# A new order of the products in the last half of a turn, output products in four groups, and one sum on GpSimd

## The edit

The list of products and TensorE's program are reordered from place 16 of a turn on: gate and up of tiles 8 and 9, the down products, the residual products and the turned inputs of the state space come half a step earlier, and the step-size products 1 to 3 come after the picks (`comb`) 6 and 7. The output product of the next sequence, before in two groups of two tiles, is in four groups of one tile, at places 29, 30, 30 and 31, and so is its addition to x on VectorE. The places of the instructions of VectorE, ScalarE, GpSimd and of the DMA queue that belong to them move along. The last sum of the softplus moves from VectorE to GpSimd; VectorE keeps the maximum.

```diff
-                         ("g", 9), ("up", 9), ("dt", 1), ("comb", 6), ("comb", 7), ("dt", 2), ("dt", 3)]
+                         ("g", 9), ("up", 9), ("comb", 6), ("comb", 7), ("dt", 1), ("dt", 2), ("dt", 3)]
                       + [("down", i) for i in range(NT)]
-                      + [("res", j) for j in range(NB)] + [("mxT", 0), ("mxT", 1), ("o", 0), ("o", 1)], ahead=1)
-        early = [("o", 0), ("o", 1)]
+                      + [("res", j) for j in range(NB)]
+                      + [("mxT", 0), ("mxT", 1)] + [("o", i) for i in range(NT)], ahead=1)
+        early = [("o", i) for i in range(NT)]
...
# SyncE
-                    if a and n == 13 and more(t):
+                    if a and n == 12 and more(t):
                         sp.wait_ge(pt.ready, pt.done(t, "down", NT - 1))
                         load_gated(t + 1)
-                    if a and n == 14:
+                    if a and n == 13:
                         store_x2(t)
...
# GpSimd
+            def step_sizes(seq, r, pair):
+                part = slice(2 * pair, 2 * pair + 2)
+                pool.wait_ge(soft_max, 2 * seq + pair + 1)
+                nc.gpsimd.tensor_tensor(m_dt[r][:, part, :], m_dt[r][:, part, :], xc[:, part, :], ALU.add)\
+                    .then_inc(dt_done, 1)
...
+                    if b and n in (11, 13):
+                        step_sizes(t - 1, 1 - r, (n - 11) // 2)
-                    if a and n == 13:
+                    if a and n == 12:
                         rstd(m, t)
...
# VectorE
-            def add_o(seq, k):
-                if k == 0:
+            def add_o(seq, i):
+                if i == 0:
                     dve.wait_ge(x_in, 16 * (seq + 1))
-                dve.wait_ge(pt.ready, pt.done(seq - 1, "o", k))
-                tiles = f0_x[:, 2 * k:2 * k + 2, :].rearrange("p i e -> p (i e)")
-                nc.vector.tensor_tensor(tiles, pt.psum("o", k)[:, :], tiles, ALU.add).then_inc(pt.free("o", k), 1)
+                dve.wait_ge(pt.ready, pt.done(seq - 1, "o", i))
+                nc.vector.tensor_tensor(f0_x[:, i, :], pt.psum("o", i)[:, 0:E], f0_x[:, i, :], ALU.add)\
+                    .then_inc(pt.free("o", i), 1)
...
-            def step_sizes(seq, r, pair, s):
+            def larger(seq, pair):
                 part = slice(2 * pair, 2 * pair + 2)
                 dve.wait_ge(soft_log, seq * NB + 2 * pair + 2)
                 dve.wait_ge(soft_low, 2 * seq + pair + 1)
-                s.mark(nc.vector.tensor_tensor(xc[:, part, :], xc[:, part, :], low, ALU.max))
-                s.wait()
-                nc.vector.tensor_tensor(m_dt[r][:, part, :], m_dt[r][:, part, :], xc[:, part, :], ALU.add)\
-                    .then_inc(dt_done, 1)
+                nc.vector.tensor_tensor(xc[:, part, :], xc[:, part, :], low, ALU.max).then_inc(soft_max, 1)
...
-                    if at == 1:
-                        add_o(t, 0)
-                    if at == 2:
-                        add_o(t, 1)
+                    if at in (0, 1):
+                        add_o(t, 2 * at)
+                        add_o(t, 2 * at + 1)
...
-                    for j in {8: (0,), 9: (1,), 10: (2,), 11: (3,), 12: (4,), 13: (5,), 14: (6,), 16: (7,), 18: (8,),
-                              20: (9,)}.get(at, ()):
+                    for j in {8: (0,), 9: (1,), 10: (2,), 11: (3,), 12: (4,), 13: (5,), 14: (6,), 16: (7,), 17: (8,),
+                              19: (9,)}.get(at, ()):
                         hide(t, j, d)
...
-                    for j in {14: (0,), 15: (1,), 16: (2,), 17: (3,), 18: (4,), 19: (5,), 21: (6, 7)}.get(at, ()):
+                    for j in {14: (0,), 15: (1,), 16: (2,), 17: (3,), 18: (4,), 19: (5,), 20: (6, 7)}.get(at, ()):
                         weigh_hidden(t, j)
-                    for i in {23: (0,), 24: (1,), 25: (2,), 26: (3,)}.get(at, ()):
+                    for i in {22: (0,), 23: (1,), 24: (2,), 25: (3,)}.get(at, ()):
                         add_down(t, i)
-                    if at == 26:
+                    if at == 25:
                         middle_statistics(t)
...
# ScalarE
-                    for j in {7: (0,), 8: (1,), 9: (2,), 10: (3,), 11: (4,), 12: (5,), 13: (6,), 15: (7,), 17: (8,),
-                              19: (9,)}.get(at, ()):
+                    for j in {7: (0,), 8: (1,), 9: (2,), 10: (3,), 11: (4,), 12: (5,), 13: (6,), 15: (7,), 16: (8,),
+                              18: (9,)}.get(at, ()):
                         silu(t, j)
-                    if at == 28:
+                    if at == 27:
                         pt.wait_read(act, t, "up", H0 - 1)
                         normalise(m, t)
-                    if at == 31:
+                    if at == 30:
                         for k in range(KE):
                             copy_T(m_xT[r], t, "mxT", k)
...
                 def gates(at):
-                    if at == 29:
+                    if at == 28:
                         if b:
                             act.wait_ge(dt_done, 2 * t)
                         for j in range(NB):
                             activate_res(t - 2, j)
...
# TensorE
-            def outputs(t, k):
-                if k == 0:
+            def outputs(t, i):
+                if i == 0:
                     pe.wait_ge(gated_in, 16 * (t + 2))
-                pe.wait_ge(pt.free("o", k), pt.before(t, "o", k))
-                for i in (2 * k, 2 * k + 1):
-                    out = pt.psum("o", k)[:, i % 2 * E:(i % 2 + 1) * E]
-                    for g in range(NCG):
-                        nc.tensor.matmul(out, f0_h[:, g, i * P:(i + 1) * P], o_w[:, g, :], start=(g == 0), stop=False)
-                    last = nc.tensor.matmul(out, one_row[:, :], o_b[:, :], start=False, stop=True)
-                last.then_inc(pt.ready, 1)
+                pe.wait_ge(pt.free("o", i), pt.before(t, "o", i))
+                out = pt.psum("o", i)[:, 0:E]
+                for g in range(NCG):
+                    nc.tensor.matmul(out, f0_h[:, g, i * P:(i + 1) * P], o_w[:, g, :], start=(g == 0), stop=False)
+                nc.tensor.matmul(out, one_row[:, :], o_b[:, :], start=False, stop=True).then_inc(pt.ready, 1)
...
                         run(d, ("ranks",), ranks, t)
+                        gate_ups(8)
                     if at == 17:
-                        gate_ups(8)
                         combs(4)
                     if at == 18:
                         run(b, ("dt", 0), step_size, t, 0)
                         combs(5)
+                        gate_ups(9)
                     if at == 19:
-                        gate_ups(9)
+                        combs(6, 7)
                         run(b, ("dt", 1), step_size, t, 1)
-                    if at == 20:
-                        combs(6, 7)
-                        run(b, ("dt", 2), step_size, t, 2)
-                    if at == 22:
-                        run(b, ("dt", 3), step_size, t, 3)
-                        run(a, ("down", 0), down, t, 0)
-                    if 23 <= at < 26:
-                        run(a, ("down", at - 22), down, t, at - 22)
-                    if 26 <= at < 30:
-                        run(s, ("res", at - 26), residual, t, r, at - 26)
-                    if at == 30:
+                    if at in (20, 21):
+                        run(b, ("dt", at - 18), step_size, t, at - 18)
+                    if 21 <= at < 25:
+                        run(a, ("down", at - 21), down, t, at - 21)
+                    if 25 <= at < 29:
+                        run(s, ("res", at - 25), residual, t, r, at - 25)
+                    if at == 29:
                         for k in range(KE):
                             run(a, ("mxT", k), transpose_x, m, t, t, "mxT", k)
-                        run(a and more(t), ("o", 0), outputs, t, 0)
-                    if at == 31:
-                        run(a and more(t), ("o", 1), outputs, t, 1)
+                    for i in {29: (0,), 30: (1, 2), 31: (3,)}.get(at, ()):
+                        run(a and more(t), ("o", i), outputs, t, i)
```

More of the change, by code:

```diff
@@ L874, in mixtures_and_scan @@
         soft_log = sem("soft_log")
+        soft_max = sem("soft_max")
         dt_done = sem("dt_done")
@@ L1301, in enter_statistics @@
             def enter_statistics(seq):
-                for k in range(2):
-                    pt.wait_read(dve, seq - 1, "o", k)
+                for i in range(NT):
+                    pt.wait_read(dve, seq - 1, "o", i)
                 statistics(f0, seq)
@@ L1436, in scan_inputs @@
                     if at == 23:
-                        step_sizes(t - 1, 1 - r, 0, sm)
+                        larger(t - 1, 0)
                     if at == 27:
-                        step_sizes(t - 1, 1 - r, 1, sm)
+                        larger(t - 1, 1)
                         sm.close()
@@ L1931, in _ @@
             pe.sem_inc(pt.ready, pt.total - len(early))
-            for k in range(2):
-                outputs(-1, k)
+            for i in range(NT):
```

(3 more changed lines are left out.)

## What the kernel has to compute

```python
x = x + toeplitz_attention(layernorm(x))   # ends in out = u * conv(v); out @ o_w + o_b
x = x + mixture0(layernorm(x))             # 16 routed and 2 shared experts, all computed, then weighed
x = x + state_space(layernorm(x))          # see below
x = x + mixture1(layernorm(x))             # 8 experts, the best 2 of each token

def state_space(x):                        # 512 inner features, 16 states each
    xc, res = split(x @ W_in)
    xs = silu(conv4(xc))
    dt = softplus(dt_r @ W_dt + b_dt)      # dt_r, B, C are parts of xs @ W_x
    h[t] = exp(dt[t] * A) * h[t-1] + dt[t] * B[t] * xs[t]
    y = sum over n of h * C + xs * D
    return (y * silu(res)) @ W_out
```

## Where the time went without the edit

| | before |
|---|---|
| median of 3 executions | 4733.09 us |
| the profiled execution | 4727.06 us, span 4725.3 us |
| TensorE busy | 3922.8 us (83%) |
| VectorE busy | 3165.2 us (67%) |
| ScalarE busy | 2565.2 us (54%) |
| GpSimd busy | 2130.0 us (45%) |

### One profiled run, no edit

One profiled execution on the slowest core, in us unless ns is written; L12 is line 12 of the kernel. 1 busy time (PEld: TensorE's weight loads), 2 busy tenths in 40 slices (PEclk: granted clock), 3 DMA queues, 4 the chain that ended last, 5 costly groups with the idle time before them and its releaser, 6 DMA issues. The chain is left out here.

```text
span 4725.3 us, 67105 instructions
## 1 busy us (share of the span) xinstructions
PE 3922.8 (83%) x21236; PEld 2715.7 (57%) x21236; DVE 3165.2 (67%) x5066; ACT 2565.2 (54%) x3411; POOL 2130.0 (45%) x1344
## 2 busy tenths in 40 slices
PE   5899999778888888888887888888888866479998
PEld 5776666344455455555554545555546444368887
DVE  6444444323988889888889898888888989611111
ACT  3877677414756556656566566565565644223222
POOL 2000000002456465564554655645646557468786
PEclk8999999889888888988988889888888866689999
DMA  3566567741122122221221122212212111068886
GB/s 108 130 170 168 163 169 194 227 135 54 48 66 65 50 61 61 61 57 54 70 61 54 57 65 59 57 52 70 63 52 61 41 41 43 27 190 218 221 222 166
DMA packets 320358, 464.51 MB, mean 98 GB/s; under 512 B 32505, under 2 KB 200570, under 8 KB 309610
## 3 DMA queue, kind: packets, MB, share of 16 engines
q1 hardware_dynamic: 278314, 340.14, 25.2%
q0 software_dynamic: 41664, 119.73, 9.6%
HBM read 364.32 MB, written 106.73 MB: 100 GB/s over the span
## 5 line engine op out<-in xcount | busy, mean ns | idle before, releaser
L1098 POOL TENSOR_TENSOR m_dBx<-dtx,m_B 128x1024 f32<-128x1024 f32 x512 | 1207.0, 2361 | 1224.2 <-DVE m_h L1360 1223.5
L1573 ACT ACTIVATE bank<-m_dt,A 128x512 f32<-128x512 f32 x1024 | 696.1, 689 | 1019.1 <-DVE m_h L1360 1016.5
L1360 DVE TENSOR_TENSOR_SCAN m_h<-bank,m_dBx 128x512 f32<-128x512 f32 x1024 | 1192.0, 1205 | 61.5 <-ACT bank L1573 40.4
L1808 PE MATMUL bank<-ident,m_h 128*128 128x128 f32 x4096 | 681.8, 318 | 267.2 <-DVE m_acc L1373 247.7
L1808 PEld LDWEIGHTS bank<-ident,m_h 128*128 128x128 f32 x4096 | 552.8, 164 | 510.7 <-DVE m_h L1360 180.9
L1373 DVE SCALAR_TENSOR_TENSOR m_acc<-bank,m_CT,m_acc 128x512 f32<-128x512 f32 x960 | 667.5, 736 | 226.8 <-PE bank L1808 224.6
L1702 PE MATMUL bank<-f_xT,gu_w 128*128 128x512 f32 x1280 | 635.1, 643 | 3.7 <-issue 2.0
L1702 PEld LDWEIGHTS bank<-f_xT,gu_w 128*128 128x128 f32 x1280 | 259.0, 214 | 277.6 <-issue 266.4
L592 PE MATMUL t_bank<-t_T,t_V 128*16 128x128 f32 (+3 forms) x6144 | 398.6, 280 | 0.0
L1052 POOL MEMSET half<- 128x4 f32 x1 | 0.1, 102 | 817.9 <-issue 817.9
L592 PEld LDWEIGHTS t_bank<-t_T,t_V 128*16 128x16 f32 (+3 forms) x6144 | 314.7, 118 | 83.7 <-issue 78.9
(11 more groups left out here) (220 smaller groups left out, 5937.2 us busy)
## 6 DMA issues: line engine op xcount, KB each, us to landing
m_B<-b_rows SPq DMA_DIRECT2D x256, 256.0 KB, 3.3
t_T<-pad_coefficients SPq DMA_DIRECT2D x192, 304.0 KB, 3.7
gu_w<-in_gu_w SPq DMA_DIRECT2D x160, 256.0 KB, 3.9
convolved<-t_result SPq DMA_DIRECT2D x96, 256.0 KB, 2.4
t_conv<-convolved SPq DMA_DIRECT2D x96, 256.0 KB, 3.9
gated<-t_gated SPq DMA_DIRECT2D x96, 256.0 KB, 3.7
f_h<-gated SPq DMA_DIRECT2D x16, 1536.0 KB, 9.6
out<-f_x SPq DMA_DIRECT2D x32, 512.0 KB, 4.2
```

The costliest lines, as they stand in the source:

```text
L1098: nc.gpsimd.tensor_tensor(m_dBx[:, part, :], dtx[:, part, :], m_B[:, n % 2, :].unsqueeze(1).to_broadcast([P, HALF, L]), ALU.mult)\
L1360: nc.vector.tensor_tensor_scan(m_h[n % 2][:, j, :], decay_bank[k % RING_A][:, :], m_dBx[:, j, :], 0.0, ALU.mult, ALU.add).then_inc(scanned, 1)
L1573: nc.scalar.activation(decay_bank[k % RING_A][:, :], m_dt[r][:, j, :], ACT.Exp, scale=A[:, j, n:n + 1])\
L1808: last = nc.tensor.transpose(ph.psum("h", n, i)[:, j * P:(j + 1) * P], m_h[n % 2][:, j, i * P:(i + 1) * P], ident[:, :])
```

## Forecast, written ahead of the run

VectorE was taken to set the pace in the scanning turns. Per turn 2.2 + 3 + 1 - 2 = 4.2 us, counted for 13 of 16 turns, gave 55 us, so 4678 us, range 4635 to 4728.

## Measured

New time over old: 1.0194, so slower.

| | before | after |
|---|---|---|
| median | 4731.5 us (4 executions) | 4817.17 us (4809.45 to 4823.86, 4 executions) |
| ratio to before | | 1.0194, 95% interval 1.018 to 1.0207 |
| the profiled execution | 4727.06 us, span 4725.3 us | 4809.45 us, span 4807.7 us |
| TensorE, VectorE, ScalarE, GpSimd busy | 3922.8, 3165.2, 2565.2, 2130.0 us | 3930.8, 3142.5, 2561.5, 2168.9 us |
| idle ahead of VectorE's 960 accumulations | 226.8 us | 374.1 us |

The change makes the kernel 1.94% slower, where 1.2% faster was forecast. VectorE is busy 22.7 us less, and yet the span is 82.4 us longer. The page's fifth part says where: the first fence is its line of the accumulations before, the second the same line after (busy us, mean ns, then the idle time just ahead of them and what ended most of it).

The account below looks back on a forecast made before the run.

Parts of the forecast that it names:

- VectorE sets the pace: Scanning turns: VectorE is busy in nearly every slice, stopping in a turn's last half only where TensorE or ScalarE come late.
- gate and up of tile 9 now reach ScalarE before its second step-size tile: Last half of a turn: should save about 1 us of VectorE's 1.23 us stop and the one just before it.
- The strongest way to a slower kernel: GpSimd's chain late, its two sums each delaying scan inputs or gates 3 us: about 4760 us; slower by over 0.2%: 0.12.
- The sum on GpSimd: Step sizes' second addition leaves VectorE, saving 2.45 us a turn; 0.29 us more for output additions, net 2.2 us.
- GpSimd's own price: GpSimd pays about 2.2 us per moved sum; as it idles there between scan inputs, nothing is counted.
- The output products in four groups: End of a turn: blocks of one, two, one tile over three half-steps; 3 of VectorE's 6.85 us stops go.
- The gates on ScalarE wait for the later sum: Residual's gates on ScalarE wait for GpSimd's later step-size sum; 2 us a turn given back.

## Looking back

### Why the prediction was wrong

The prediction was 4678 us, 55 us faster, with 80% for faster. Measured were 4817.17 us against 4731.5 us, a ratio of 1.0194. The main cause is a product that was moved half a step forward, gate and up of expert tile 8 from place 17 of a turn to 16. Put back alone, the changed kernel takes 4685.7 us (ratio 0.9918), so the move costs 130 us; made alone in the kernel before, it costs 164 us (4887.29 against 4722.94 us).

How it costs them: the products of TensorE take turns in four PSUM banks in a fixed order, and up 8 gets the bank in which the turned C rows of another sequence lie. ScalarE reads those rows at place 17. While TensorE came to up 8 at place 17 too, behind the states that VectorE needs, that copy was done in time. At place 16 TensorE stands up to 4.80 us in front of the bank (59.1 us in 14 turns). ScalarE has the silu of tile 8 ahead of the copy, for which it needs gate 8, then a table load back and two decays. The turned states come behind up 8, and in 13 turns VectorE stands 8.6 to 11.0 us where it did not stand before, 133.8 us together. The Trainium skill, "PSUM — Partial Sum Buffer", section "Engine vs sequencer instructions", says that matmuls start and complete in program order and that ScalarE's queue is a strict FIFO; by that rule the states cannot pass the waiting product, nor the copy the silu, and the trace agrees: in one turn up 8 starts at 2427.35 us, behind the copy of 2427.10 us, and the states only at 2430.93 us, behind both.

Point by point:

- VectorE sets the pace, and stops only for late products and decays: right in the main, and that is why the new stop of TensorE counted nearly in full: with tile 8 put back a middle turn is 9.1 us shorter.
- The step that failed was a missing term: the earlier place of tile 8's products, which costs 130 us, 91 of them by the wait for the bank, was put at nothing. The prediction looked for the stops that the reordering would take away, and priced "gate and up of tile 9 now reach ScalarE before its second step-size tile" (1 us). It did not ask of tile 8, moved in the same way, which bank it takes and who reads that bank last. The strongest way to a slower kernel was sought at GpSimd, as about 4760 us. The bank order was in the list of products of the kernel before, and so was the copy's place on ScalarE.
- The bank is most of it, not all. With ScalarE's copy of C moved ahead of the silu, and the products of tile 8 left at 16, the wait for the bank is gone and the kernel takes 4722.46 us (ratio 1.0002, interval 0.9975 to 1.0029): 91 of the 130 us. Of the 39 us that are left, the two profiled executions (4705.35 us, and 4685.5 us with tile 8 put back) hold 20 us. They don't lie in the middle turns, 186.1 against 185.9 us: there VectorE waits 3.69 us behind the eight products of tile 8 in the one kernel and 3.33 us in the other, half a step later. The first four turns are 13.5 us longer and what follows the first 13 is 8.6 us longer, against 2.3 us less ahead of them; why is open. The other 19 us are the distance of that execution from the median of its kernel, whose executions spread from 4690 to 4762 us as their granted clock falls from 0.898 to 0.886.
- The sum on GpSimd, 2.2 us a turn net: a gain, but through a price that was taken as fixed. Put back on VectorE in the changed order, it costs 42 us (ratio 1.0283 against 1.0194), about 3 us a turn, as the sum takes 2.086 us there. Against the kernel before only 1.7 us a turn went (maximum and sum 5.89 us, the maximum alone 4.17 us), less 0.3 us for the additions in four parts, since the maximum that stayed rose from 1.719 to 2.086 us. Sum and maximum both stretch when GpSimd works beside them. GpSimd's own price was right, 2.179 us each for an estimate of 2.2.
- The output products in four groups, 3 us a turn to be gained: wrong. With two groups again (and tile 8 put back) the kernel takes 4663.53 us, ratio 0.9888 against 0.9918: the four groups cost some 14 us, if anything. With four groups VectorE's stops around them are 1.7 to 1.8, 4.00 and mostly 0.6 us, with two groups 2.4 and 4.00 us: one block of two tiles still stands whole between two scans and costs its 4.00 us, and the stop of the other was only divided. The middle turns are 1.5 us shorter with two groups; VectorE stands 0.6 us less in the last 34 us of a turn and 0.85 us less in its first 80 us. Why it does so in the first 80 us is open.
- Tile 9 before the second step-size tile, 1 us: not measured alone. The stops of 1.65, 1.23 and 2.85 us in the second half of a turn of the kernel before are gone with tile 8 put back, and one of 3.33 us stands ahead of them. From 80 us behind the start of a middle turn to 34 us before its end, VectorE stands 8.2 us before and 5.6 us with tile 8 put back. So the moves there, all but that of tile 8, save 2.6 us together.
- The gates on ScalarE wait for the later sum, 2 us given back: seen, at 1.45 us. ScalarE stands 1.47 us for GpSimd's sum, and the scan behind waits 2.75 us instead of 1.30 us, in some turns of the changed kernel and in all middle turns with tile 8 put back.
- Without the one missing term the forecast of faster would have held, but not its size. With tile 8 put back the kernel is 37 us faster than the one before (4685.7 against 4722.94 us), where 55 us were forecast, and a middle turn is 1.9 us shorter instead of 4.2 us. That the time is so near the 4678 us of the forecast is in part luck: terms erred in opposite ways, the saved work and the output products too large, the moves in the middle too small, and the kernel before took 10 us less beside this run than the 4733 us that the forecast started from.

### What to carry to other kernels

Where products take turns in a few banks, moving one forward also moves its wait for the reader of the product before it in that bank: name that reader and its place on its engine before pricing the move, and move it along first. With that bank free, the same eight products ahead of the states cost a middle turn nothing that the trace shows (186.1 against 185.9 us): there they only moved a stop of 3.3 to 3.7 us by half a step. Look at every moved item in a bundle, not only at those whose old stop is visible: here three parts of one change, each measured by undoing it in a changed kernel, were worth -42, about +14 and +130 us.

### What the runs showed of the hardware

- An addition or maximum of 128x1024 with both operands in SBUF takes VectorE 1.19 to 1.23 us when no arithmetic of GpSimd runs beside it, and in the kernel with the sum back on VectorE up to 3.26 us when some does. Its timeline has both, in one turn; beside the first sum GpSimd only starts gathers (`DMA_INDIRECT`), beside the second it makes scan inputs. GpSimd can pay too: of its two scan inputs from 2512.03 us the first takes 2.35 us and the second, which shares 2.2 us with the long sum, 3.32 us, where the median of all is 2.36 us.

```profile
2495.48 1.23 DVE L1360 TENSOR_TENSOR m_dt<-m_dt,m_xc 128x1024 f32<-128x1024 f32 x1
...
2515.50 3.25 DVE L1360 TENSOR_TENSOR m_dt<-m_dt,m_xc 128x1024 f32<-128x1024 f32 x1
```

```profile
2512.03 5.64 POOL L1106 TENSOR_TENSOR m_dBx<-dtx,m_B 128x1024 f32<-128x1024 f32 x2
```

  The Trainium skill, "GPSIMD Engine Reference", section "1. Specifications", says that the SBUF interfaces are shared with VectorE, with contention for instructions with two SBUF inputs; the trace agrees, and the scans, which read one operand from PSUM, stay at 2.30 to 2.40 us for two in all kernels.
- A stop of TensorE is followed by slower products. In the kernel after, up 8, behind 4.80 us of standing, ran at the lower of the two clocks (1.2 GHz, granted 0.50 in its stretch) and took 3.78 us, and gate 8, behind 3.13 and 0.30 us, took 3.48 us at 0.55. Before the change the two together took 4.54 us at 0.79. Not all of that is the bank's doing: with the copy moved ahead and no stop at the bank they took 5.32 us at 0.69, and with tile 8 put back, behind 3.24 us of standing, 6.39 us at 0.57; eight such products at full clock take 3.60 us (2354.10 to 2357.70 us of that kernel, granted 1.00). The windows (stretch, length, busy us and instructions of PE, PEld, DVE, ACT and POOL, the granted clock, DMA share, GB/s), the first two from the kernel after, the third from the one before:

```profile
2419.08:2422.56 3.48, 3.47 (x4) 0.97 (x4) 2.19 (x2) 0.00 (x0) 1.21 (x1) 0.55 0.00 0
2427.35:2431.13 3.78, 3.78 (x5) 1.61 (x6) 0.00 (x0) 0.00 (x0) 0.00 (x0) 0.50 0.02 4
...
2390.70:2395.17 4.47, 4.47 (x9) 1.72 (x9) 4.25 (x10) 2.91 (x5) 2.36 (x1) 0.79 0.01 2
```
